# Attention and mixture of experts: rows scattered during attention, addresses from segment sums, the experts' loop written out

**Profile.** The page is one execution under the profiler, slowest core; times in us unless marked ns, Lnnn a source line. Parts: engine busy times, 40 slices in busy tenths (PEclk is TensorE's granted clock), DMA queues, the critical chain, the costliest instruction groups (busy, mean ns, idle before and its releaser), DMA issues.

```text
span 428.5 us, 11374 instructions
## 1 busy us (share of the span) xinstructions
PE 378.9 (88%) x2972; PEld 359.2 (84%) x2973; DVE 282.1 (66%) x1303; ACT 209.1 (49%) x754; POOL 199.2 (46%) x332
## 2 busy tenths in 40 slices
PE   6999999999950997599999999999998999999970
PEld 5899999999940996599999888899888899999970
DVE  3588888888877997344455566666555666677770
ACT  3777777777730000355556455555445555433320
POOL 2133333333342001432333777777777777554554
PEclk9999999999995555599999999999999999999995
DMA  2382323232310000456555665665655666566620
GB/s 68 124 234 65 92 63 92 65 90 65 106 53 28 0 2 0 163 193 213 203 201 205 205 210 191 217 209 196 213 205 190 216 215 211 205 223 222 222 99 31
DMA packets 48327, 62.17 MB, mean 145 GB/s; under 512 B 5400, under 2 KB 26272, under 8 KB 48288
## 3 DMA queue, kind: packets, MB, share of 16 engines
q1 hardware_dynamic: 44192, 52.97, 35.2%
q0 software_dynamic: 4096, 8.72, 7.8%
HBM read 12.06 MB, written 8.72 MB: 48 GB/s over the span
## 4 chain that ended last, share of the span: by engine, by line
PE 83%; DVE 6%; issue 4%; POOL 3%; ACT 2%; DMA 1%; ACTq 0%; DVEq 0%; POOLq 0%
PE bank L781 34%; PE bank L790 15%; PE bank L684 7%; PE bank L699 7%; PE bank L754 4%; PE bank L674 4%; PE bank L692 3%; PE bank L668 3%; PE bank L769 3%; PE bank L663 2%; DVE blktok L1022 2%; DVE rowhot L1020 2%; POOL out_dram L520 1%; ACT act L606 1%; DVE gated L1062 1%
## 5 line engine op out<-in xcount | busy, mean ns | idle before, releaser
L781 PE MATMUL bank<-xT_all,w_now 128*128 x1248 | 169.5, 280 | 10.1 <-DVE gated L1062 6.6
L781 PEld LDWEIGHTS bank<-xT_all,w_now 128*128 128x128 f32 x1248 | 154.1, 195 | 14.2 <-issue 14.1
L606 ACT ACTIVATE act<-bank 128x256 f32<-128x256 f32 x156 | 59.9, 384 | 120.1 <-PE bank L781 115.7
L1062 DVE TENSOR_TENSOR gated<-act,bank 128x256 f32<-128x256 f32 x156 | 65.5, 420 | 70.4 <-ACT act L606 68.4
L501 POOL DMA_INDIRECT row_in<-rows,aim_at x64 | 63.2, 987 | 89.1 <-ACT aim_at L609 74.9
L790 PE MATMUL bank<-w2s,gated 128*128 x624 | 95.9, 277 | 0.1
L790 PEld LDWEIGHTS bank<-w2s,gated 128*128 128x128 f32 x624 | 82.1, 192 | 0.3 <-issue 0.3
L520 POOL DMA_INDIRECT out_dram<-res,token x64 | 63.9, 999 | 26.4 <-issue 15.6
L1071 DVE SCALAR_TENSOR_TENSOR rows_all<-bank,rows_all 128x128 f32 x156 | 54.2, 348 | 28.6 <-issue 27.4
L566 ACT ACTIVATE prob<-bank,nmax 128x256 f32<-128x256 f32 x64 | 29.8, 470 | 21.2 <-DVE nmax L859 21.2
L754 PE MATMUL bank<-blktok,rowhot 128*128 128x64 f32 x128 | 28.2, 422 | 11.2 <-DVE blktok L1022 11.2
(11 more groups left out here) (138 smaller groups left out, 527.9 us busy)
## 6 DMA issues: line engine op xcount, KB each, us to landing
w_now<-w SPq DMA_DIRECT2D x156, 256.0 KB, 2.5
rows<-rows SPq DMA_DIRECT2D x16, 276.0 KB, 3.2
xv<-in_L_attn_x_dram SPq DMA_DIRECT2D x32, 128.0 KB, 2.1
w<-in_L_ffn_w_dram SPq DMA_DIRECT2D x2, 1024.0 KB, 5.8
w2s<-in_L_ffn_w_dram SPq DMA_DIRECT2D x2, 512.0 KB, 5.0
row_in<-rows,aim_at POOLq DMA_INDIRECT x64, 2.6
out_dram<-res,token POOLq DMA_INDIRECT x64
w_in<-in_L_attn_W_qkv_dram SPq DMA_DIRECT2D x1, 192.0 KB
```

The lines of the kernel that those rows point to most:

```text
L606: act.activation(act1[:, k], h_ps[k][:, 0:HC * P], ACT.Silu).then_inc(act_ready, 1)
L781: ins = pe.matmul(h_ps[k][:, c * P:(c + 1) * P], w_now[:, slot, c * P:(c + 1) * P], xT_flat[:, bass.ds(column, P)], start=True, stop=True)
L1062: ve.tensor_tensor(gated[:, 2 * m.half + k], act1[:, k], h_ps[k][:, HC * P:2 * HC * P], ALU.mult)\
```

**Timings so far.**

| what | value |
|---|---|
| time, median of 3 | 431.29 us |
| profiled execution's own time | 430.26 us |
| its span in the profile | 428.5 us |
| TensorE busy | 378.9 us (88%) |
| VectorE busy | 282.1 us (66%) |
| ScalarE busy | 209.1 us (49%) |
| GpSimd busy | 199.2 us (46%) |
| attention, sort, experts (from the timeline) | to about 128, to about 169, to 428.5 us |

**Computes.**

```python
qkv = einsum('bnd,ed->bne', x, W_qkv)              # q, k, v of width 128
attn = softmax(einsum('bnd,bmd->bnm', q * scale, k))
x = layernorm(x + einsum('bnm,bmd->bnd', attn, v))  # 8192 tokens
scores = softmax(x @ gate_w.T)                      # 8 experts
top_scores, sel = top_k(scores, 2)
y_e = (silu(x @ w1[e]) * (x @ w3[e])) @ w2[e]       # for the 2 chosen experts e
x = layernorm(x + sum over chosen e of top_scores * y_e)
```

**Modification.** Each row now goes to the table by an indirect DMA on GpSimd (four per group, one for each tile of 128 rows), at a place inside its group of 512 tokens that is in the order of the pairs; the row carries its token's number. The place comes from the rank matmuls of that group alone. The sums that they yield for each pair and group (28 x 16 = 448 segments) are kept by ScalarE. After attention, prefix sums over the segments and matmuls with step matrices give, for every sorted position, the address of its row, and the gathers read those addresses directly. The running count over the groups (`seen`), the positions of all tokens and the 64 one-hot tiles are gone. `row_in` has six buffers where it had four. Two small operations (`choose`, the addition of epsilon) move from GpSimd to VectorE. The experts' steps are written out on all engines but SyncE. The diff, cut to its core:

```diff
-def steps(engine, first_whole, last_whole, last, step):
-    turns = (last_whole + 1 - first_whole) // 4
...
-    for n in range(first_whole + 4 * turns, last + 1):
+def steps(last, step):
+    for n in range(last + 1):
         step(At(0, n))
...
+    GT = TG * P
+    SEGMENTS = PAIRS * GROUPS
+    CHUNKS = 4
+    CS = SEGMENTS // CHUNKS
...
-            def keep(g):
-                sp.wait_ge(scored, g + 1)
-                sp.wait_ge(nmr_ready, g + 1)
-                s = 2 * (g % 4)
-                sp.dma_start(row_tiles[g], rows1[:, s:s + 2, :, E:].rearrange("p b c r -> p (b c) r"))\
-                    .then_inc(rows_stored[g % 4], 16)
...
             def deviation(g):
-                pool.wait_ge(mv_ready, (g + 1) * TG)
-                pool.tensor_tensor(var[:], mv[:, g % 2, :, 1], eps_col[:], ALU.add).then_inc(var_ready, 1)
                 pool.wait_ge(var_ready, g + 1)
                 s = 2 * (g % 4)
                 pool.tensor_tensor(rows1[:, s:s + 2, :, E + RSTD], var[:].rearrange("p (b c) -> p b c", c=C),
                                    minus_half[:].rearrange("p (b c) -> p b c", c=C), ALU.pow).then_inc(rstd_ready, 1)
-            def choose(g):
-                pool.wait_ge(onehot_ready, g + 1)
...
-                    .then_inc(seen_ready, 1)
             def weigh(g):
                 pool.wait_ge(chosen_ready, g + 1)
                 pool.wait_ge(expd_ready, g + 1)
-                pool.tensor_tensor(weight[:], chosen[:], expd[:, g % 2], ALU.mult).then_inc(weight_ready, 1)
+                pool.tensor_tensor(weight[:], chosen[:, g % 2], expd[:, g % 2], ALU.mult).then_inc(weight_ready, 1)
             def score(g):
                 pool.wait_ge(weight_ready, g + 1)
...
                                    rtotal[:, g % 2].rearrange("p (b c) -> p b c", c=C)[:, :, :, None]
                                    .broadcast_to([P, 2, C, E]), ALU.mult).then_inc(scored, 1)
+            def scatter(g):
+                pool.wait_ge(scored, g + 1)
+                pool.wait_ge(placed, g + 1)
+                pool.wait_ge(nmr_ready, g + 1)
+                pool.wait_ge(token_put, g + 1)
+                for t in range(TG):
+                    pool.indirect_dma_start(
+                        out=rows_dram, in_=rows1[:, 2 * (g % 4) + t // C, t % C, E:], in_offset=None,
+                        out_offset=bass.IndirectOffsetOnAxis(ap=place[:, g % 4, t:t + 1], axis=0))\
+                        .then_inc(scattered[g % 4], 16)
             pool.wait_ge(made, POOL_CONSTANTS)
             deviation(0)
             for g in range(GROUPS):
-                see(g)
-                choose(g)
                 weigh(g)
                 score(g)
                 if g + 1 < GROUPS:
                     deviation(g + 1)
-            pool.wait_ge(start_ready, 1)
-            pool.tensor_tensor(started[:, 0:POOL_TILES], pairhot_all[:, 0:POOL_TILES],
-                               start[:, None, :].broadcast_to([P, POOL_TILES, PAIRS]), ALU.mult)\
-                .then_inc(started_ready, 1)
+                scatter(g)
             for s in range(4):
-                pool.wait_ge(rows_stored[s], GROUPS // 4 * 16)
+                pool.wait_ge(scattered[s], GROUPS // 4 * TG * 16)
+            pool.wait_ge(aim_known, 1)
             def gather(n):
-                pool.wait_ge(aimed, (n + 1).number)
-                pool.sem_inc(pool_turns)
+                wait(pool, block_kept, n.number - 5)
                 pool.indirect_dma_start(
-                    out=row_in[:, n.slot, :], out_offset=None, in_=rows_dram,
-                    in_offset=bass.IndirectOffsetOnAxis(ap=aim_at[:, n.slot, :], axis=0))\
-                    .then_inc(gathered[n.slot], 16)
+                    out=row_in[:, n.number % 6, :], out_offset=None, in_=rows_dram,
+                    in_offset=bass.IndirectOffsetOnAxis(ap=aim[:, n.number:n.number + 1], axis=0))\
+                    .then_inc(gathered[n.number % 6], 16)
...
+            def put_tokens(g):
+                s = 2 * (g % 4)
+                act.activation(rows1[:, s:s + 2, :, E + TOK],
+                               tok_f[:, g * TG:(g + 1) * TG].rearrange("p (b c) -> p b c", c=C), ACT.Copy)\
+                    .then_inc(token_put, 1)
+            def keep_segments(g):
+                act.wait_ge(picked_ready, g + 1)
+                act.activation(segment[:, :, :, g], rank_ps[:, 0:TG + 2:TG + 1, :], ACT.Copy, bias=float(g * GT))\
+                    .then_inc(segment_kept, 1)
...
-            def aim(n):
-                act.activation(aim_at[:, n.slot, :], sorted_f[:, bass.ds(n.number, 1)], ACT.Copy).then_inc(aimed, 1)
...
             def rank(g):
                 pe.wait_ge(pairhot_ready, g + 1)
-                pe.wait_ge(seen_ready, g + 1)
                 if g > 0:
-                    pe.wait_ge(picked_ready, g)
-                pe.matmul(rank_ps, before[:], pairhot_all[:, g * TG:(g + 1) * TG], start=True, stop=False)
+                    pe.wait_ge(segment_kept, g)
+                pe.matmul(rank_ps, before[:], pairhot[:, g % 2], start=True, stop=False)
                 for t in range(TG):
-                    ins = pe.matmul(rank_ps[:, 0:t + 1], ones[:],
-                                    seen[:, g % 2, t, None, :].broadcast_to([P, t + 1, PAIRS]),
+                    pe.matmul(rank_ps[:, 0:t + 2], ones[:],
+                              under[:, g % 2, t, None, :].broadcast_to([P, t + 2, PAIRS]), start=False, stop=False)
+                    ins = pe.matmul(rank_ps[:, t + 2:TG + 2], ones[:],
+                                    up_to[:, g % 2, t, None, :].broadcast_to([P, TG - t, PAIRS]),
                                     start=False, stop=(t + 1 == TG))
-                    if t + 1 < TG:
-                        pe.matmul(rank_ps[:, t + 1:TG], ones[:],
-                                  seen[:, (g + 1) % 2, t, None, :].broadcast_to([P, TG - 1 - t, PAIRS]),
-                                  start=False, stop=False)
                 ins.then_inc(rank_ready, 1)
...
-            pe.wait_ge(seen_ready, GROUPS)
-            pe.wait_ge(picked_ready, GROUPS)
...
-                ins.then_inc(group_done, 1)
+            pe.wait_ge(start_known, 1)
+            starts = start[:].rearrange("p q g -> p (q g)")
+            for c in range(CHUNKS):
+                pe.matmul(column_ps[:, c:c + 1], starts[:, c * CS:(c + 1) * CS], ident[:, 0:1], start=True, stop=True)
+            pe.wait_ge(jump_known, 1)
+            for c in range(CHUNKS):
+                ins = pe.matmul(column_ps[:, CHUNKS + c:CHUNKS + c + 1], jump[:, c * CS:(c + 1) * CS], ident[:, 0:1],
+                                start=True, stop=True)
+            ins.then_inc(columns_ready, 1)
             pe.wait_ge(scan_ready, 1)
             pe.matmul(bank[0][0:BLOCKS, 0:1], before[0:BLOCKS, 0:BLOCKS], scan[:, E - 1:E],
                       start=True, stop=True).then_inc(blocks_before, 1)
+            pe.wait_ge(steps_known, 1)
+            for c in range(CHUNKS):
+                pe.matmul(aim_ps, started[:, c, :], here[:, c, :], start=(c == 0), stop=False)
+            for c in range(CHUNKS):
+                ins = pe.matmul(aim_ps, ones_f[0:CS, :], earlier[:, c, :], start=False, stop=(c + 1 == CHUNKS))
+            ins.then_inc(aim_ready, 1)
...
+            def add_epsilon(g):
+                ve.wait_ge(mv_ready, (g + 1) * TG)
+                wait(ve, rstd_ready, g)
+                ve.tensor_tensor(var[:], mv[:, g % 2, :, 1], eps_col[:], ALU.add).then_inc(var_ready, 1)
...
             def pair(g):
                 ve.wait_ge(code_ready, g + 1)
-                ve.tensor_tensor(pairhot_all[:, g * TG:(g + 1) * TG], code_f[:, None, :].broadcast_to([P, TG, PAIRS]),
-                                 code[:, :, None].broadcast_to([P, TG, PAIRS]), ALU.is_equal)\
-                    .then_inc(pairhot_ready, 1)
+                pairs = code_f[:, None, :].broadcast_to([P, TG, PAIRS])
+                codes = code[:, :, None].broadcast_to([P, TG, PAIRS])
+                ve.tensor_tensor(pairhot[:, g % 2, 1:TG + 1], pairs, codes, ALU.is_equal)
+                ve.tensor_tensor(under[:, g % 2], pairs, codes, ALU.is_gt)
+                ve.tensor_tensor(up_to[:, g % 2], pairs, codes, ALU.is_ge).then_inc(pairhot_ready, 1)
...
+            def choose(g):
+                ve.wait_ge(onehot_ready, g + 1)
+                ve.tensor_tensor(chosen[:, g % 2], onehot[:, g % 2, :, 0, :], onehot[:, g % 2, :, 1, :], ALU.add)\
+                    .then_inc(chosen_ready, 1)
...
-                ve.tensor_tensor(picked[:], rank_ps, pairhot_all[:, g * TG:(g + 1) * TG], ALU.mult).then_inc(picked_ready, 1)
-            def keep_ranks(g):
+                ve.scalar_tensor_tensor(out=picked[:], in0=rank_ps[:, 1:TG + 1], scalar=float(g * GT),
+                                        in1=pairhot[:, g % 2, 1:TG + 1], op0=ALU.add, op1=ALU.mult)\
+                    .then_inc(picked_ready, 1)
+            def address_rows(g):
```

(191 more changed lines are left out.)

**Effect.** The edit saved 7.2% of the run time.

The kernel after takes 398.86 us (median of 4 runs, 397.98 to 400.21) beside 430.73 us for the kernel before (4 runs): a ratio of 0.928, 95% interval 0.925 to 0.931. The profiled execution took 398.95 us, its span is 397.2 us.

| stretch | before, us | after, us | difference |
|---|---|---|---|
| start to the last `picked` (attention) | 128.4 | 131.2 | +2.8 |
| last `picked` to the addresses (`sorted_f`, `aim`) | 40.2 | 13.1 | -27.1 |
| addresses to the first expert matmul | 8.4 | 7.7 | -0.7 |
| first expert matmul to the end | 251.5 | 245.2 | -6.3 |
| span | 428.5 | 397.2 | -31.3 |

What follows compares the result with a forecast made beforehand. The prediction took TensorE to set attention's pace, the sort to lie wholly on the path, and TensorE to be nearly always busy in the experts. Its terms: 431.3 - 26 (sort) + 5 (attention) - 5 (loop) = 405 us, range 394 to 418.

Steps and rivals of the forecast that it cites:

- The sort: Between attention and experts: removing the sort takes off 40.2 us, a chain of small operations adds about 14; saved 26 us.
- The estimate of 0.6 us for an operation on 448 segments: In the new address chain: each large operation, on 448 segments, takes 0.6 us, estimated from 0.26 us for 112 elements.
- Attention: In attention: VectorE's added compares and adds and the wider rank matmuls together cost +5 us.
- VectorE's added work would hold TensorE up now and then: In attention: about 0.9 us more per group fits VectorE's 1.25 idle on average, but some groups hold TensorE up.
- the wider rank matmuls: In attention: they add about 0.15 us per group, counted within the +5 us.
- The loop: In the experts: written out, they lose the loop's bubbles, perhaps 5 of the 8.7 us that TensorE is idle.
- GpSimd would just fit: In attention: four indirect issues per group, 5.0 us, plus power 1.0 and small work 0.5 fill 6.5 of 7.2 us.
- The way to be slower: In attention: issues of 2.1 us make GpSimd need 9.9 us per group, 43 us in all, ending near 443; slower 0.03.
- The sum: Whole kernel: 26 us saved at the sort, +5 in attention, -5 in the experts, from 431.3 to 405 us.

**Why the prediction was right.**

**The main cause of the 32 us (430.73 to 398.86) is that the 64 one-hot tiles of the sort are gone.** They stood between attention and experts with nothing beside them. With the tiles alone left out of the old kernel, the stretch from attention's last result to the sorted list fell from 40.2 to 9.2 us and the time from 430.5 to 398.7 us; the new kernel needs 13.1 us for its addresses, 27.1 less than the old. It pays 2.8 us for that in attention, and the written-out experts give 6.3 us more.

- **The sort, forecast 40.2 us off, 14 on, with an unchanged 8.4 us behind it: right.** The new chain measured 13.1 us and what follows 7.7. The estimate of 0.6 us for an operation on 448 segments held for the subtractions (0.58 and 0.64 us), not for the prefix sum (1.10 us). The forecast priced only the operations of VectorE one by one, about 5 of its 14 us, and left the rest to matmuls and handovers in one sum; the matmuls alone took 6.9 us, so that this total came out is in part luck. Luck, too, kept GpSimd's end off the path: seven row scatters were issued after attention's last result, which the forecast did not count, and the last of them landed only about 1 us ahead of the addresses.
- **Attention, forecast +5 us: the right sign, too large; +2.8 measured.** The failing part was that VectorE's added work would hold TensorE up now and then. TensorE's chain shows no such wait between 60 and 90 us; the added compares went into time in which VectorE waited for TensorE before the row maximum `nmax` (9.6 us of 80 before, 3.9 after). The period of a group grew from 7.16 to 7.30 us, of which the wider rank matmuls are about 0.1 us (0.15 forecast for them). This part is read from the traces; a kernel with the old width of rank matmuls was not tried.
- **The loop, forecast -5 us: right, a little small.** Written out in the old kernel by itself, the experts took 244.6 us instead of 251.5 and the kernel 423.7 instead of 430.5. In the new kernel they take 245.2. The forecast allowed 5 of the 8.7 us that TensorE stood idle in 180 us; 5.8 of them went.
- **GpSimd would just fit, 6.5 of 7.2 us per group: right, and as close as it said.** Four issues with their gaps and the rest fill 6.7 of 7.3 us. One issue more per group made GpSimd the limit: the period went to 7.96 us and the kernel to 409.8 us, 11 us slower.
- **The way to be slower, an issue of 2.1 us beside a busy VectorE (a price that no row showed): it didn't happen.** An issue took 1.01 us on average in attention, where VectorE was busy 88% of the time, and 0.98 us as a gather in the experts, where it was busy 61%. The longest scatter, 1.47 us, ran just after attention, beside the prefix sum; why it was longer is not shown. The Trainium skill describes a stall of this kind ("SBUF — State Buffer", section "SBUF: two separate sides"): while VectorE runs an operation in a two-port mode, such as a float32 copy within SBUF, GpSimd is kept from the port that they share and can't write its descriptors. From 20 to 128 us VectorE runs no such copy here, so attention doesn't test that.

The sum was 26 us off the span where 31.3 came: 1.8 in the sort and what follows it, 2.2 in attention, 1.3 in the loop, all on the same side.

**What to carry to other kernels.**

A stage that stands alone between two others is paid in full: the question is which engine of the neighbouring stage has room, per period, for a form of the work that can go there. Count that room in whole issues with their gaps (here 1.3 us for an indirect DMA, against 0.6 us of room left after four), since the first one too many sets the pace of the whole stage (one more here cost 11 us). And a hardware loop over several engines is worth trying written out where the engine that should be full shows a gap at every turn.

**What the runs showed of the hardware that was not expected.**

- A running sum over 448 values on VectorE took 1.09 us, a subtraction of the same size 0.63 us (the whole instructions by the timeline; their links in the chain of waits are 1.10 us and 0.58 to 0.64 us).
- Shortening the idle stage did not spare TensorE its lower clock. The granted clock was 1.00 to 128 us. Between 128 and 150 us, where TensorE was busy 8.6 of 22 us, it was 0.52, near the lower of its two levels (1.2 of 2.4 GHz). The first eight expert matmuls took 2.07 us in every kernel here, later ones 0.89, as in this line of the old kernel's chain of waits from 380 us:

```profile
380.77 0.89 PE bank L781 x8
```

- Nine turns of the loop cost 6.9 us in the old kernel, 0.77 us a turn, although its body was long: four steps of two items each, about 11.7 us at the written-out pace, which is 1.34 us for one item of a step and 1.57 us for the other.
